# The expert stage of an attention and expert block, written out group by group with its loads, splits and transposes moved ahead

### What is the reference?

```python
xn = layernorm(x)                            # x: 16 batches x 256 tokens x 256 features
# attention branch (xn2 = layernorm again, gamma, beta; h = xn2 @ W1.T)
pair = relu(h[:, :, None, :] - h[:, None, :, :] + b1)     # every pair of tokens of a batch, 128 wide
pair = relu(pair @ W2.T + b2)                              # 64 wide
sim  = pair @ W3.T + b3                                    # one number for each pair, diagonal set to 0
top_idx = top_k(sim, 25)                                   # 25 partners for each token
attn = softmax over those 25 of q.k / sqrt(2), 32 heads of 2;  out = (attn @ v) @ Wout.T + bout
# expert branch on xn: each of 4096 tokens goes to 2 of 8 experts, 1280 slots for each expert
gate, up = split(slots @ w_up_gate[e])                     # 256 -> 2 x 176
expert_out = (silu(gate) * up) @ w_down[e]                 # 176 -> 256
# shared branch: the same form for all tokens, 256 -> 2 x 704 -> 256
result = x + (xn + attention) + weighted expert rows + shared
```

### What does the change do?

All 40 groups are written out, without pairs or loops. The transposes, slots_high and slots_low are made two groups ahead (`AHEAD = 2`) everywhere, with a third buffer `xTe`. Groups 0 and 1 are transposed into PSUM banks 7 and 4, before the last layer 3.

SyncE waits only for the last batch copy before it loads the weights of expert 0 and the first slots. GpSimd splits the weights of expert 0 between the two gather tiles of the last but one batch, in the main stage. The weights of expert 1 are loaded as soon as that split is over. From there the load of each expert's weights comes one expert earlier in SyncE's stream than its use. ScalarE and VectorE split experts 1 to 5 (`HIGH_AT`, `LOW_AT`), GpSimd 0, 6 and 7.

VectorE takes the last similarities (`take_sims`) after the low parts of groups 0 and 1. The attention of a tile has eight pieces, one for each group; the last is at group 35 (it was at group 27). The exp's of the last three tiles are behind groups 11, 22 and 31. The gathers of those tiles are paced by finished gate_up groups, three to a group.

```diff
+    AHEAD = 2
-        xTe_r = [halves(f"xTe{i}", DC * 256, DC, 256) for i in range(2)]
+        xTe_r = [halves(f"xTe{i}", DC * 256, DC, 256) for i in range(AHEAD + 1)]
         def ps_xt(g):
-            return ps[:, 6 + g % 2, :].rearrange("p (c n) -> p c n", c=DC)
+            bank = (7, 4)[g] if g < 2 else 6 + g % 2
+            return ps[:, bank, :].rearrange("p (c n) -> p c n", c=DC)
-        WEIGHTS_AT = {(0, 2): 1, (0, 8): 2, (1, 3): 3, (1, 8): 4, (2, 3): 5}
-        PEELED = 3
+        HIGH_AT = {2: 1, 7: 2, 12: 3, 17: 4, 22: 5}
+        LOW_AT = {3: 1, 8: 2, 13: 3, 18: 4, 23: 5}
+        ON_POOL = (0, 6, 7)
+        ALL = GB * (E // 2)
-        EXP_GROUP = {(0, 8): NT - 3, (1, 6): NT - 2, (2, 5): NT - 1}
+        EXP_GROUP = {11: NT - 3, 22: NT - 2, 31: NT - 1}
# SyncE
-            sp.wait_ge(r1_dve, NB * BSTEPS)
-            sp.wait_ge(r1_act, NB * BSTEPS)
+            sp.wait_ge(batch_copied, 2 * NB)
             load_weights(0)
             sp.wait_ge(scattered, 16 * 2 * NT)
             for g in range(GPE):
-                load_slots(0, g)
+                load_slots(g)
+            sp.wait_ge(we_low, 3)
+            load_weights(1)
...
+            for g in range(ALL):
+                if g + GPE < ALL:
+                    sp.wait_ge(xt_done, g + 1)
+                    load_slots(g + GPE)
+                if g >= BEHIND:
+                    store_group(g - BEHIND)
+                e = g // GPE + 1
+                if g % GPE == GPE - 1 and e + 1 < E:
+                    sp.wait_ge(we_low, 3 * e + 3)
+                    load_weights(e + 1)
# GpSimd
+                    if paced < r and (r - paced) % 3 == 0:
+                        wait_alone(pool, "pool", gu_done, GATHER_GROUP[b * HALVES + h] + (r - paced) // 3)
...
+            def split_expert(e):
+                wait_alone(pool, "pool", we_loaded, (e + 1) * 48)
+                if e >= 2:
+                    wait_alone(pool, "pool", down_done, (e - 1) * GPE)
+                split(expert_weights(e % 2), we_high, we_low, 3 * e)
+            GATHER_GROUP = {NT - 3: 0, NT - 2: 4, NT - 1: 15}
...
+                    if b == NB - 2 and h:
+                        wait_alone(pool, "pool", gathered[0], (b + 1) * (16 * TOPK))
+                        split_expert(0)
                     gather_tile(b, h, False, TOPK if b < NB - 2 else LAST_PACED[h] if b == NB - 2 else 0)
+            for h in range(HALVES):
+                wait_alone(pool, "pool", gathered[h], NB * (16 * TOPK))
+            for e in ON_POOL[1:]:
+                split_expert(e)
             pool.wait_ge(attn_step, AS * NT)
             pool.wait_ge(shared_loaded, 16 * 4)
# TensorE
-            layer3(NB * BSTEPS, BSTEPS - 1)
+            def transpose_slots(g):
+                if g == 1:
+                    pe.wait_ge(r2_done, NB * BSTEPS - 2)
+                if g == 2:
+                    pe.wait_ge(sim_taken, NT)
+                if g >= 3:
+                    pe.wait_ge(xt_low, g - 1)
...
+            def gate_up(g):
+                i = g // GPE
+                if g % GPE == 0:
+                    pe.wait_ge(we_low, 3 * i + 3)
+                pe.wait_ge(xt_low, g + 1)
+                if g >= 2:
+                    pe.wait_ge(mul_done, g - 1)
...
+            for g in range(AHEAD):
+                transpose_slots(g)
+            layer3(NB * BSTEPS, BSTEPS - 1)
+            for g in range(ALL):
+                if g + AHEAD < ALL:
+                    transpose_slots(g + AHEAD)
+                gate_up(g)
+                if g >= BEHIND:
+                    down(g - BEHIND)
+            for g in range(ALL - BEHIND, ALL):
+                down(g)
# ScalarE
+            def expert_group(g):
+                if g + AHEAD < ALL:
+                    slots_high(g + AHEAD)
+                act.wait_ge(gu_done, g + 1)
...
+                if g in HIGH_AT:
+                    weights_high(HIGH_AT[g])
+                if g in EXP_GROUP:
+                    exp_scores(EXP_GROUP[g])
-            weights_high(0)
+            for g in range(AHEAD):
+                slots_high(g)
             exp_scores(NT - 4)
# VectorE
+            def expert_group(g):
+                if g + AHEAD < ALL:
+                    slots_low(g + AHEAD)
+                gate_times_up(g)
+                activations_low(g)
+                if g in LOW_AT:
+                    weights_low(LOW_AT[g])
+                if g in TOPK_AT:
+                    last_topk(*TOPK_AT[g])
+                if g in ATTENTION_AT:
+                    last_attention(*ATTENTION_AT[g])
+            TOPK_AT = {1: (NT - 2, 0, 1), 2: (NT - 2, 2), 3: (NT - 2, 3), 6: (NT - 1, 0), 11: (NT - 1, 1), 13: (NT - 1, 2), 14: (NT - 1, 3)}
+            ATTENTION_AT = {0: (NT - 4, 4), 4: (NT - 4, 5), 5: (NT - 4, 6), 6: (NT - 4, 7)}
+            for t, scores, sums in ((NT - 3, (7, 8, 9, 10), (12, 15, 16, 17)), (NT - 2, (18, 19, 20, 21), (23, 24, 25, 26)),
+                                    (NT - 1, (27, 28, 29, 30), (32, 33, 34, 35))):
...
-            take_sims(NB - 1)
-            dve.wait_ge(l3_done, NB * GROUPS)
-            dve.wait_ge(r1_act, NB * BSTEPS)
+            dve.wait_ge(l2_done, NB * BSTEPS)
             for high, low in (*wdn_r, *hTe_r):
-            weights_low(0)
-            for g in range(2):
-                slots_low(0, g)
+            for g in range(AHEAD):
+                slots_low(g)
+            take_sims(NB - 1)
+            for g in range(ALL):
+                expert_group(g)
```

More of the change, by code:

```diff
@@ L444, in _ @@
             sp.dma_start(w3win[G2:2 * G2, 33:34], w3_d.rearrange("o g -> g o")).then_inc(consts_loaded, 16)
-            AHEAD = 4
-            for b in range(1, AHEAD):
+            LOADS = 4
+            for b in range(1, LOADS):
                 sp.wait_ge(x_loaded, 16 * b)
@@ L617, in gather_tile, with split @@
                         in_offset=bass.IndirectOffsetOnAxis(ap=gidx[:, h, r:r + 1], axis=0)).then_inc(gathered[h], 16)
+            def split(parts, high_done, low_done, done):
+                for i, (w, high, low) in enumerate(parts):
+                    nc.gpsimd.tensor_copy(high, w).then_inc(high_done, 1)
+                    wait_alone(pool, "pool", high_done, done + (i + 1))
+                    nc.gpsimd.tensor_tensor(low, w, high.bitcast(f32), ALU.subtract).then_inc(low_done, 1)
+                    wait_alone(pool, "pool", low_done, done + (i + 1))
+            def split_expert(e):
[4 more added lines that the diff above has]
+            GATHER_GROUP = {NT - 3: 0, NT - 2: 4, NT - 1: 15}
             EARLY = 4
@@ L851, in down @@
                         last = products(ps_down(g)[:, n, :], [h[rows, m, n * P:(n + 1) * P] for h in hTe_r[g % 2]],
-                                        [h[rows, m, :] for h in wdn_r[i]], m == 0, m == 1)
+                                        [h[rows, m, :] for h in wdn_r[i % 2]], m == 0, m == 1)
                 last.then_inc(down_done, 1)
-            def expert_pair(j, first):
-                transpose_slots(j, 0, first)
-                for g in range(GB):
-                    if g < GB - 1:
-                        transpose_slots(j, g + 1, first)
-                    gate_up(j, g, first)
-                    if not (first and g < BEHIND):
-                        down(j, g - BEHIND, first)
-            expert_pair(0, True)
-            with pe.Fori(1, E // 2) as j:
-                expert_pair(j, False)
-            for g in range(GB - BEHIND, GB):
-                down(E // 2 - 1, g, False)
+            for g in range(AHEAD):
[7 more added lines that the diff above has]
+                    down(g - BEHIND)
+            for g in range(ALL - BEHIND, ALL):
+                down(g)
             pe.wait_ge(shared_split, 4)
@@ L1058, in _, with slots_high @@
[L1058 to L1068 removed]
+            def slots_high(g):
+                act.wait_ge(xt_done, g + 1)
+                if g == 0:
+                    act.wait_ge(l2_done, NB * BSTEPS)
+                if g > AHEAD:
+                    act.wait_ge(gu_done, g - AHEAD)
+                nc.scalar.activation(xTe_r[g % (AHEAD + 1)][0][:, :, :], ps_xt(g), ACT.Copy).then_inc(xt_high, 1)
@@ new lines, in copy_down @@
+            def copy_down(g):
+                act.wait_ge(down_done, g + 1)
+                if g >= 2:
+                    act.wait_ge(y_stored[g % 2], g // 2 * 16)
+                nc.scalar.activation(oute[g % 2], ps_down(g), ACT.Copy).then_inc(down_copied, 1)
+            def expert_group(g):
+                if g + AHEAD < ALL:
+                    slots_high(g + AHEAD)
+                act.wait_ge(gu_done, g + 1)
+                if g >= 2:
+                    act.wait_ge(h_low, g - 1)
+                nc.scalar.activation(sge[g % 2][0:IM, 0, :], ps_gate(g), ACT.Silu)
+                nc.scalar.activation(sge[g % 2][TAIL:2 * TAIL, 1, :], ps_tail(g)[0:TAIL], ACT.Silu).then_inc(silu_done, 1)
+                if g >= BEHIND:
+                    copy_down(g - BEHIND)
```

(15 more changed lines are left out.)

181 lines of the change are left out of this document (46 added, 135 removed).

### Where does the old version spend its time?

The page is one execution under the profiler, slowest core; times in us unless marked ns, Lnnn a source line. Parts: engine busy times, 40 slices in busy tenths (PEclk is TensorE's granted clock), DMA queues, the critical chain, the costliest instruction groups (busy, mean ns, idle before and its releaser), DMA issues.

```text
span 1799.9 us, 33525 instructions
## 1 busy us (share of the span) xinstructions
PE 1658.4 (92%) x9092; PEld 739.2 (41%) x9092; DVE 1514.7 (84%) x4279; ACT 1457.7 (81%) x2723; POOL 1121.8 (62%) x1045
## 2 busy tenths in 40 slices
PE   6989999999999999999999999999976878899897
PEld 5732222222222222222222222222246877877776
DVE  5876789999999999999999999999967675555555
ACT  4689999999999999999999999999965555423131
POOL 2203467777777777777777777776655501666564
PEclk9999999999999999999999999999988998999998
DMA  4511111121211212122111211111154533212131
GB/s 135 202 51 59 40 40 52 56 57 49 56 49 57 57 50 57 48 58 57 49 57 48 58 53 53 52 47 41 44 167 130 150 100 118 85 55 91 49 93 58
DMA packets 74726, 127.22 MB, mean 71 GB/s; under 512 B 21824, under 2 KB 43200, under 8 KB 74688
## 3 DMA queue, kind: packets, MB, share of 16 engines
q0 software_dynamic: 31744, 69.27, 14.0%
q1 hardware_dynamic: 42944, 57.53, 9.8%
HBM read 86.85 MB, written 35.65 MB: 68 GB/s over the span
## 4 chain that ended last, share of the span: by engine, by line
ACT 52%; issue 14%; PE 13%; DVE 10%; POOL 3%; DMA 1%; ACTq 1%; DVEq 0%; POOLq 0%
ACT arena L967 31%; ACT arena L980 18%; PE ps L809 7%; PE ps L768 4%; POOL arena L679 3%; ACT arena L984 1%; DVE hTe_low L1419 1%; DVE hTs_low L1488 1%; PE ps L779 1%; DMA arena<-slot_outputs,ysidx 1%; DVE xTe_low L1407 1%; DVE arena L1413 1%; ACT hTe_high L1051 1%; DVE arena L1326 1%; DVE arena L1256 1%
## 5 line engine op out<-in xcount | busy, mean ns | idle before, releaser
L615 POOL DMA_INDIRECT arena<-kv_rows,gidx x800 | 848.7, 1061 | 319.3 <-issue 226.3
L768 PE MATMUL ps<-arena,w2t 128*64 128x512 f32 x4096 | 946.8, 600 | 21.9 <-ACT arena L980 8.3
L967 ACT ACTIVATE arena<-arena 128x256 f32<-128x256 f32 x1696 | 804.7, 651 | 1.9 <-DVE arena L1246 1.9
L1256 DVE TENSOR_SCALAR arena<-arena 128x256 f32<-128x256 f32 x2400 | 746.0, 370 | 23.0 <-PE ps L768 20.7
L980 ACT ACTIVATE arena<-ps,b 128x1024 f32<-128x1024 f32 x512 | 639.7, 1250 | 5.5 <-PE ps L768 5.4
L768 PEld LDWEIGHTS ps<-arena,w2t 128*64 128x64 f32 x4096 | 273.3, 136 | 682.8 <-issue 577.1
L779 PE MATMUL ps<-arena,w3win 128*32 128x512 f32 x2048 | 272.8, 605 | 10.5 <-DVE arena L1267 10.3
L1092 ACT ACTIVATE arena<-ps 128x512 f32<-128x512 f32 x40 | 24.0, 599 | 152.9 <-PE ps L809 152.9
L779 PEld LDWEIGHTS ps<-arena,w3win 128*32 128x32 f32 x2048 | 40.3, 108 | 220.0 <-issue 180.1
L601 POOL DMA_INDIRECT slot_inputs<-xstage,istage x64 | 76.1, 1189 | 87.3 <-issue 70.4
L809 PE MATMUL ps<-xTe_high,wug_high 128*112 128x256 f32 (+1 forms) x240 | 77.5, 323 | 54.3 <-DVE xTe_low L1407 54.2
(11 more groups left out here) (144 smaller groups left out, 2020.3 us busy)
## 6 DMA issues: line engine op xcount, KB each, us to landing
arena<-kv_rows,gidx POOLq DMA_INDIRECT x800
slot_inputs<-arena SPq DMA_DIRECT2D x16, 640.0 KB, 3.9
arena<-slot_inputs SPq DMA_DIRECT2D x40, 256.0 KB, 3.2
slot_outputs<-arena SPq DMA_DIRECT2D x40, 256.0 KB, 2.1
xn<-in_L_attn_x_dram SPq DMA_DIRECT2D x16, 256.0 KB, 2.9
xstage<-xn SPq DMA_DIRECT2D x16, 256.0 KB
arena<-in_L_attn_x_dram SPq DMA_DIRECT2D x8, 512.0 KB, 3.8
out_dram<-arena SPq DMA_DIRECT2D x8, 512.0 KB, 4.6
```

What stands on the lines that cost most here:

```text
L615: pool.indirect_dma_start(out=kvg[:, h, r, :], out_offset=None, in_=kv_dram, in_offset=bass.IndirectOffsetOnAxis(ap=gidx[:, h, r:r + 1], a ...
L768: last = nc.tensor.matmul(ps_l2(s)[v * G2:(v + 1) * G2, u, :], w2t[:, :], r1[:, s % R1, 4 * u + 2 * v:4 * u + 2 * v + 2, :], start=True, s ...
L967: last = nc.scalar.activation(r1[:, s % R1, k, :], hneg_now, ACT.Relu, bias=hb_now[:, at:at + 1])
L1256: row = nc.vector.tensor_scalar(r1[:, s % R1, k, :], hneg_now, hb_now[:, at:at + 1], 0.0, ALU.add, ALU.max)
```

### What were the times without the change?

| | us |
|---|---|
| median of 3 runs | 1806.66 (1804.5 to 1807.19) |
| the profiled execution | 1801.61 |
| its span | 1799.9 |
| TensorE, busy | 1658.4 (92%) |
| VectorE, busy | 1514.7 (84%) |
| ScalarE, busy | 1457.7 (81%) |
| GpSimd, busy | 1121.8 (62%) |

### What was expected?

VectorE was taken to set the end of the expert-group stage; 20.6 us of waits plus 2.7 at the start less 1.0 for the split made 22.3 won, 1806.66 to 1784.4. Range 1778 to 1792; eight in ten, 1772 to 1798.

### Faster or slower?

New time over old: 0.9866, so faster.

The changed kernel takes 1781.24 us (median of 4 runs, 1779.99 to 1782.55) against 1805.58 us for the kernel before: ratio 0.9866, 95% interval 0.9849 to 0.9883. That is 24 us less. The forecast was 1784.4, with a range of 1778 to 1792. The profiled execution took 1779.99 us, with a span of 1778.2; by the sum against the profiled execution of before it was to be 1779.3.

A forecast was written before the change was run, and what follows sets the result against it.

The forecast's parts named there:

- the sum: Whole kernel: 20.6 us of waits plus 2.7 at the start less 1.0 for the split, 22.3 us won.
- the fixed part: Expert groups: VectorE's 0.91 us wait per group for ScalarE's high part, fixed by the order of the stream.
- the three exps: Behind groups 11, 22 and 31: VectorE still waits 1.8, 4.9 and 3.2 us, 9.9 in all, so nothing won.
- The stage without waits: VectorE, first multiply to last low part: 200.1 of 230.6 us are its own, 5.0 us a group against TensorE's 4.01.
- two groups ahead and no boundary: Waits at the three boundaries between pairs, 3.70 to 4.48 us each, were taken to fall to zero.
- The start: Between last layer 3 and gate_up 0, 5.5 us: 2.7 won by early weight split and transposes, bounds 0 and 5.5.
- the hold: Main stage: GpSimd's split of expert 0 delays VectorE by 2.5 us, 1.0 lost after 1.5 of cover; bounds 0 and 4.8.
- The end: GpSimd's shared split ends just before it would be waited for: cost 0, 1 us of cover, last stretch 2.7.
- SyncE, TensorE's loops, gathers: Expert stage: weight loads have over 5 us of cover, gathers end four groups before use, written-out loops taken at zero.
- Exps hidden too: Rival, chance 0.10: the waits at the exps vanish too, 30.5 + 2.7 = 33 us won, giving 1773.5.

The follow-up runs named there:

- The memset: The changed kernel with one more memset of 384 columns on VectorE behind each of the 40 groups: 1795.75 us, ratio 0.9961.
- the doubled transposes: The changed kernel with each group's four transposes made twice on TensorE: 1782.11 us, ratio 0.9882.
- one ahead: The changed kernel with slots transposed one group ahead instead of two (AHEAD = 1): 1778.12 us, ratio 0.9856.
- Weights early: The changed kernel with the weight copies and low parts of experts 1 to 5 one group earlier: 1780.55 us, ratio 0.9869.
- the tail as before: The changed kernel with last attention, top-k and exps at the groups of the kernel before, gathers not paced: 1776.84 us, ratio 0.9847.
- With GpSimd silent: The changed kernel with GpSimd's shared split held back until VectorE's last low part is done: 1789.21 us, ratio 0.9913.
- one swap: The changed kernel with the slots' low part of group g+2 behind the multiply of g instead of ahead of it on VectorE: 1754.84 us, ratio 0.9726.

### Why was the prediction right, and where its steps were not?

**The bound and the waits.** Right and shown: of 30.5 us of waits beyond the fixed part 10.0 remain, against 9.9 in the sum, and the three exps cost 1.7, 4.8 and 3.2 against 1.8, 4.9 and 3.2. The memset and the doubled transposes show that VectorE's stream is the bound. The stage without waits stayed 201.3 against 200.1.

**What removed them.** The prediction named "two groups ahead and no boundary" together. Depth is not it: one ahead gives the same time. Weights early and the tail as before show no gain from the places of the extras either, and the early split is worth 1.7 to 3.2 us. What is left is the boundary between pairs, with the writing out that removed it. This is by elimination: no run puts the boundaries back by themselves, and one ahead was not tried together with the tail as before.

**The start.** gate_up 0 began at 1323.3, 1.7 earlier, which is 2.7 - 1.0 as in the sum; that it fits to a tenth is partly luck, since the last batch itself began 0.5 later in this execution. VectorE's last relu ended 76.3 us after the start of the batch copy instead of 73.9, 2.4 against the 2.5 that I took for the hold. ScalarE's last second relu came 0.8 us later behind that copy here, 0.7 to 2.2 in the other kernels with the early split, against my 1.0. My list of what fills the 5.5 us between layer 3 and gate_up 0 left out the loads: ScalarE waited 2.71 us for the weights there and TensorE 2.04 for slots. What I hadn't counted at all: TensorE stood at 2.4 GHz (clock 1.00 from 1317 to 1329, where it was 0.77 to 1325 and 0.60 from there before, behind idle times of 2.04 and 1.54 us), so gate_up 0 took 2.38 instead of 3.75 us, and the first multiply came 3.1 earlier, not 1.7.

**The end.** The shared split ended at 1537.16 and the shared stage began at 1541.82: 4.7 us of cover, where I gave it 1. But the last stretch behind the low parts grew from 2.7 to 3.95, since TensorE came to its last down products after waits of 2.98, 0.50 and 1.25 us for low parts, at the low clock (the last twelve matmuls took 2.93 us). This and the start's surplus cancel, which is luck: neither was in the sum.

**Missed.** VectorE's waits for Silu were to fall to about 14 us and fell to 5.8: the exps cost what was reckoned, but over half of it shows up as waits for the slots' high parts. TensorE was to wait for VectorE's multiply in place of the slots. It waits for the low parts of weights, 17.4 us in five waits, since they stand two groups before their use and TensorE leads by as much. The step "SyncE, TensorE's loops, gathers" looked at loads and not at this. This costs nothing, as weights early shows; had TensorE been the bound, the forecast would have been up to 17 us out. The low clock that follows some of these waits (gate_up 25 took 3.92 us after 5.08 us of idling) also stayed covered.

**The hold by GpSimd.** A pair of low parts takes 0.86 us alone and 3.67 to 4.50 beside GpSimd's subtraction. With GpSimd silent the stage is 9.3 us shorter, and the split in the main stage makes VectorE's last relu 2.3 to 3.9 us later. The Trainium skill (SBUF - State Buffer, "SBUF: two separate sides") has the two share "an exclusive lock, not a bandwidth split", and the traces agree: of all runs here, the 115 low parts that begin during a GpSimd copy or subtraction end 0.27 to 0.29 us behind it, and one that doesn't meet any takes its 0.43 us. Where the prediction went wrong is in what is held. It let the relu pieces pass, since they have one tensor input, and let only the folds and weigh block. In the changed kernel a relu piece is held as well (VectorE, then GpSimd):

```profile
1304.63 0.82 DVE L1262 TENSOR_SCALAR arena<-arena 128x256 f32<-128x256 f32 x1
```

```profile
1304.58 0.73 POOL L628 TENSOR_TENSOR wdn_low<-arena,wdn_high 112x256 fp32r<-112x256 f32 x1 [0.18 <-POOL wdn_high L626]
```

It takes 0.34 us where GpSimd is not splitting. Two more take 0.86 and 0.85 us, and the pieces together lose 1.7 us beside the split (0.7 to 3.0 in the other kernels), against 1.5 for the one fold of 1.84 us (0.34 alone). That the 2.5 us came out right is therefore in part luck. The same page has the lock taken also by a VectorE operation "in a 2-port perf mode", which the prediction left out; whether the relus run in one no run here shows. VectorE's multiplies and slots_low, which have one input in PSUM, aren't held: beside GpSimd's subtraction of 1523.27 to 1525.12 two multiplies take their 0.85 us, and slots_low its 0.69.

**A rival's sum.** "Exps hidden too" adds 30.5 + 2.7 and leaves out the 1.0 of the split; with it the rival is 1774.5 and not 1773.5.

### What carries over to other kernels?

Sum an engine's waits and take off the part that its own stream fixes; what is left is the most that a reordering can win, and the forecast is that less the waits that the new order must keep. Long waits of an engine that leads are no cost: test with a dummy instruction on each engine in question (here VectorE and TensorE) before moving its waits about. Then look at the fixed part itself: here the change made a lead of two groups and left it idle, and one swap that puts ready work into a 0.91 us wait won as much as the whole change.

### What did the runs show of the hardware that was not expected?

- A relu piece on VectorE, with one tensor input in SBUF, is held by GpSimd like one with two. In all the runs 22 of them began during a GpSimd copy or subtraction and ended 0.14 to 0.15 us behind it (0.82 instead of 0.34 us in the row above). Multiplies and slots_low, with one input in PSUM, kept their time (0.42 and 0.69 us).
- One memset of 384 columns on VectorE takes 378 ns; put in 40 times, 15.2 us of stage.
- Cutting a GpSimd stretch of 15.9 us into parts of 352 columns made it 20.1 us: six more copies with their subtractions, each with 0.17 to 0.18 us of handover and its own fixed cost (0.95 us for a subtraction of 352 columns, against 3.2 for 1408).
- After its idle times TensorE ran groups at the low clock in both kernels (mean granted clock 0.86 and 0.88 in the window of 59 us from 1325 on), though the idling was less by 6 us.
